# Group norm, projection and bf16 parts of the first convolutional block done batch by batch inside the first attention

**Profile.** One profiled execution on the slowest core, in us unless ns is written; L12 is line 12 of the kernel. 1 busy time (PEld: TensorE's weight loads), 2 busy tenths in 40 slices (PEclk: granted clock), 3 DMA queues, 4 the chain that ended last, 5 costly groups with the idle time before them and its releaser, 6 DMA issues. The chain is left out here.

```text
span 187.2 us, 3182 instructions
## 1 busy us (share of the span) xinstructions
PE 158.7 (85%) x1105; PEld 111.5 (60%) x1105; DVE 118.0 (63%) x371; ACT 69.6 (37%) x182; POOL 57.5 (31%) x93
## 2 busy tenths in 40 slices
PE   7999459689999998998679999899998958999920
PEld 2688249188889895774235544456874435776520
DVE  2157669268679797446454278468574798745474
ACT  2462021114453445531546323576325203552130
POOL 6056094056655764415300037300015120000030
PEclk9999855769999999999999999999999999999995
DMA  6980002845550000283000000000000000000002
GB/s 156 383 345 16 0 0 56 177 131 132 112 130 0 5 2 4 58 209 141 4 0 0 0 0 0 2 4 0 2 0 0 4 0 0 0 0 0 4 0 56
DMA packets 6505, 9.97 MB, mean 53 GB/s; under 512 B 2767, under 2 KB 5016, under 8 KB 6106
## 3 DMA queue, kind: packets, MB, share of 16 engines
q1 hardware_dynamic: 6080, 9.29, 17.4%
q10 hardware_dynamic: 410, 0.48, 1.0%
HBM read 8.46 MB, written 1.31 MB: 52 GB/s over the span
## 5 line engine op out<-in xcount | busy, mean ns | idle before, releaser
L457 PE MATMUL bank<-onesb 128*128 128x512 bf16 x141 | 36.9, 407 | 1.0 <-DVE onesb L1131 1.0
L416 POOL TENSOR_TENSOR half_mem<-identb,nm 128x256 bf16<-128x256 bf16 x32 | 19.5, 613 | 20.1 <-DVE nm L1202 19.6
L457 PEld LDWEIGHTS bank<-onesb 128*128 128x128 bf16 x141 | 14.0, 105 | 16.5 <-issue 3.8
L1202 DVE TENSOR_REDUCE nm<-bank 128x2 bf16<-128x352 f32 x32 | 16.5, 517 | 9.3 <-PE bank L573 8.8
L969 ACT ACTIVATE mid_mem<-mid_mem 128x352 f32<-128x352 f32 x20 | 9.9, 497 | 21.9 <-DVE mid_mem L1213 21.9
L571 PE MATMUL bank<-stack_mem 72*128 72x176 bf16 x64 | 13.2, 250 | 2.0 <-DMA stack_mem<-q_parts 1.7
L591 PE MATMUL bank<-stack_mem 72*128 72x176 bf16 x64 | 14.2, 247 | 0.0
L597 PE MATMUL bank<-half_mem,onesb 128*128 128x176 bf16 x64 | 13.9, 244 | 0.0
L573 PE MATMUL bank<-half_mem,identb 128*128 128x176 bf16 x64 | 13.2, 249 | 0.0
L448 POOL TENSOR_TENSOR mid_mem<-mid_mem,bias_mem 128x256 f32<-128x256 f32 x2 | 1.6, 817 | 28.8 <-DVE mid_mem L1531 28.8
L1213 DVE TENSOR_TENSOR mid_mem<-bank,bias_mem 128x352 f32<-128x352 f32 x20 | 10.2, 513 | 0.1
(11 more groups left out here) (273 smaller groups left out, 362.7 us busy)
## 6 DMA issues: line engine op xcount, KB each, us to landing
bias_mem<-bias_q SPq DMA_DIRECT2D x1, 1408.0 KB, 8.4
bias_mem<-bias_k SPq DMA_DIRECT2D x1, 1408.0 KB, 11.7
stack_mem<-q_parts SPq DMA_DIRECT2D x11, 96.0 KB
mid_mem<-w SPq DMA_DIRECT2D x1, 1024.0 KB, 7.1
stack_mem<-k_parts SPq DMA_DIRECT2D x10, 96.0 KB
mid_mem<-w2b SPq DMA_DIRECT2D x1, 512.0 KB, 7.8
q_parts<-half_mem SPq DMA_DIRECT2D x4, 96.0 KB, 2.8
WAs<-wa SPq DMA_DIRECT2D x1, 382.1 KB
```

The lines of the kernel that those rows point to most:

```text
L416: pool.tensor_tensor(diag1[:, b % 2, h, :].rearrange("p (q k) -> p q k", q=TB), identb[:, :].unsqueeze(1).to_broadcast([P, TB, P]), nm1[:, ...
L457: pe.matmul(idle[:, :].rearrange("p (k q) -> p k q", k=4), onesb[:, :], onesb[:, :].unsqueeze(1).to_broadcast([P, 4, P]), start=True, stop ...
L1202: dve.tensor_reduce(nm1[:, n // NH, n % NH, :], bank[n % 2][:, 0:TB * SPAN].rearrange("p (q k) -> p q k", q=TB), AX.X, ALU.max, negate=Tru ...
```

**Timings so far.**

| stretch of the profile, us | what runs | PE busy, us | granted clock of TensorE |
|---|---|---|---|
| 0.00 to 13.30 | loads, scores and values of the first attention | 12.15 | 1.00 |
| 13.30 to 20.00 | rest of the first attention | 6.24 | 1.00 |
| 20.00 to 25.70 | group norm | 0.79 | 0.66 |
| 25.70 to 29.20 | projection of queries and keys | 3.48 | 0.50 |
| 29.20 to 37.70 | values, filler matmuls, stacks landing | 6.76 | 0.63 |
| 37.70 to 64.00 | head steps of the second attention | 25.91 | 0.94 |

**Task.**

```python
x = _L0_conv_ref(x, ...)                      # one-head attention over 256 tokens, plus x
x = x + _L1_conv_ref(_gn(x), ...)             # group norm (32 groups of 2 channels), then 8-head
                                              # attention in 7x7 neighbourhoods with a bias table
t = _to_tokens(x)
t = t + _L2_attn_ref(_ln_t(t))
t = t + _L2_ffn_ref(_ln_t(t), ...)            # top 2 of 8 experts for each image
t = t + _L3_attn_ref(_ln_t(t), ...)
t = t + _L3_ffn_ref(_ln_t(t), ...)            # top 1 of 8 experts for each token, with a capacity

def _gn(v, G=32, eps=1e-05):
    B_, H_, W_, C_ = v.shape
    g = v.reshape(B_, H_, W_, G, C_ // G)
    m = jnp.mean(g, axis=(1, 2, 4), keepdims=True)
    s = jnp.var(g, axis=(1, 2, 4), keepdims=True)
    return ((g - m) / jnp.sqrt(s + eps)).reshape(v.shape)
```

**Patch.**

- The group norm is done for each batch by itself. The turned X1 goes to banks 0 and 1, the small group sums to free columns of the same bank. The square of the mean is added before the group sum; a second small matmul with a negated matrix gives minus the mean, and the epsilon comes in as a 65th row. GpSimd takes four powers on one column each, between its casts of the bias table, which now begin behind the first of them.
- ScalarE normalises all four batches and makes the high bf16 parts straight from the PSUM banks; VectorE makes the two lower parts. The copies of the turned probabilities S_PT move from VectorE to ScalarE.
- The steps of the four batches are interleaved in a fixed order on TensorE, ScalarE and VectorE, as the lists of calls show. The value projection stays behind the last batch, and so do the eight filler matmuls.
- Queries and keys have one tensor in DRAM. A batch has two stores (two parts, then three, on 128 rows), both from the SP queue, where it had three. ScalarE issues its three loads of batch 0 between the high part of batch 2 and the normalisation of batch 3.
- In the later layer norms the variance plus epsilon, and the negated mean where ScalarE normalises, move from GpSimd to VectorE. The power, and the offset for ScalarE, stay on GpSimd.

```diff
@@ -87,8 +87,7 @@
-        q_parts = nc.dram_tensor("q_parts", (B, 3, C, N), BF16, kind="Internal").ap()
-        k_parts = nc.dram_tensor("k_parts", (B, 5, C, N), BF16, kind="Internal").ap()
+        qk_parts = nc.dram_tensor("qk_parts", (B, 5, 2 * C, N), BF16, kind="Internal").ap()
         W8 = sb("W8", [D0, 2 * C1])
...
@@ -288,32 +287,20 @@
-        def store(queue, b, target, source, parts):
-            queue.wait_ge(sem("qk_part"), 3 * b + parts)
-            queue.dma_start(target.rearrange("i r n -> r i n"), source[:, 0:parts, b * N:b * N + N]) \
+        def store_parts(queue, b, parts, at):
+            queue.wait_ge(sem("qk_part"), 2 * b + parts - 1)
+            queue.dma_start(qk_parts[b, at:at + parts].rearrange("i r n -> r i n"), part[:, 0:parts, b * N:b * N + N]) \
                 .then_inc(sem(f"parts_stored{b}"), 16)
...
         def load_stack(queue, b, pieces):
-            queue.wait_ge(sem(f"parts_stored{b}"), 3 * 16)
+            queue.wait_ge(sem(f"parts_stored{b}"), 2 * 16)
             for kind, piece in pieces:
...
+                side, stack = (0, QS) if kind == "queries" else (1, KSt)
+                first = 0 if kind == "queries" else piece
+                stack = stack[3 * HD * piece:3 * HD * piece + 3 * HD]
+                rows = qk_parts[b, first:first + 3].rearrange("i (d s h) n -> s (i d) (h n)", d=HD, s=2)[side]
+                queue.dma_start(stack[:, b, :, :].rearrange("r h n -> r (h n)"), rows) \
                     .then_inc(sem(f"stack_landed{b}"), 16)
         def final(sp):
...
@@ -333,13 +320,12 @@
             sp.dma_start(biasK[:, :, :], bias_k).then_inc(sem("biasK_landed"), 16)
             sp.dma_start(WAs[:, :], wa).then_inc(sem("wa_landed"), 16)
-            store_repeated(sp, 0)
-            store_queries(sp, 0)
+            store_parts(sp, 0, 2, 3)
+            store_parts(sp, 0, 3, 0)
             load_stack(sp, 0, [("keys", 1), ("queries", 0), ("queries", 1)])
             for b in range(1, B):
-                store_repeated(sp, b)
-                store_queries(sp, b)
-                store_keys(sp, b)
+                store_parts(sp, b, 2, 3)
+                store_parts(sp, b, 3, 0)
                 load_stack(sp, b, [(kind, piece) for piece in range(3) for kind in ("queries", "keys")])
             sp.wait_ge(sem("x2_done"), B)
             sp.dma_start(W2A[:, :, :], w2a).then_inc(sem("w2a_landed"), 16)
...
@@ -363,21 +350,28 @@
             pool.wait_ge(sem("biasQ_landed"), 16)
             pool.tensor_copy(biasQb[:, :, :], biasQ[:, :, :]).then_inc(sem("pool_const"), 1)
+            def group_rstd(b):
+                pool.wait_ge(sem("gn_v"), b + 1)
+                pool.tensor_tensor(gn_r[:, b:b + 1], gn_v[:, b:b + 1], mhalf[0:C, 0:1], ALU.pow) \
+                    .then_inc(sem("gn_rstd"), 1)
+            group_rstd(0)
             pool.wait_ge(sem("biasK_landed"), 16)
-            pool.wait_ge(sem("pool_const"), 7)
+            pool.wait_ge(sem("pool_const"), 9)
             some_heads = slice(PE_HEADS[0], NH, PE_HEADS[1] - PE_HEADS[0])
             pool.tensor_copy(bias_part[:, 0, :, :], biasK[:, some_heads, :]).then_inc(sem("bias_part"), 1)
             pool.wait_ge(sem("bias_part"), 1)
             pool.tensor_tensor(bias_rest[:, :, :], biasK[:, some_heads, :], bias_part[:, 0, :, :], ALU.subtract) \
                 .then_inc(sem("bias_part"), 1)
-            pool.wait_ge(sem("gn_step"), 2)
-            pool.tensor_tensor(gn_r[:, :], gn_v[:, :], mhalf[0:C, 0:B], ALU.pow).then_inc(sem("gn_rstd"), 1)
+            group_rstd(1)
             pool.wait_ge(sem("bias_part"), 2)
             pool.tensor_copy(bias_part[:, 1, :, :], bias_rest[:, :, :]).then_inc(sem("bias_part"), 1)
+            group_rstd(2)
             pool.wait_ge(sem("bias_part"), 3)
             pool.tensor_tensor(bias_part[:, 2, :, :], bias_rest[:, :, :], bias_part[:, 1, :, :], ALU.subtract) \
                 .then_inc(sem("bias_part"), 1)
+            group_rstd(3)
             for k, (tile, value) in enumerate([
                     (XN["a"][:, :, C:C1], 1.0), (XN["c"][:, :, C:C1], 1.0), (XF["a"][C:C1, :], 1.0),
                     (XF["b"][C:C1, :], 1.0),
...
@@ -391,21 +385,13 @@
                 n = LN_STEPS.index((s, half * T // 2, T // 2) if s != "a" else (s, TB * half, TB))
                 t = slice(LN_STEPS[n][1], LN_STEPS[n][1] + LN_STEPS[n][2])
-                pool.wait_ge(sem("ln_mv"), n + 1)
-                pool.tensor_scalar(ln_ve[s][:, t], ln_mv[s][:, t, 1], LN_EPS, None, ALU.add) \
-                    .then_inc(sem("ln_ve"), 1)
-                on_act = (s, half) in ON_ACT
-                if on_act:
-                    pool.tensor_scalar(ln_nm[s][:, t], ln_mv[s][:, t, 0], -1.0, None, ALU.mult) \
-                        .then_inc(sem("ln_nm"), 1)
                 pool.wait_ge(sem("ln_ve"), n + 1)
                 pool.tensor_tensor(ln_rs[s][:, t], ln_ve[s][:, t], mhalf[:, t], ALU.pow).then_inc(sem("ln_rs"), 1)
-                if on_act:
+                if (s, half) in ON_ACT:
                     pool.wait_ge(sem("ln_rs"), n + 1)
-                    pool.wait_ge(sem("ln_nm"), 2 * ON_ACT.index((s, half)) + 1)
+                    pool.wait_ge(sem("ln_nm"), ON_ACT.index((s, half)) + 1)
                     pool.tensor_tensor(ln_nb[s][:, t], ln_nm[s][:, t], ln_rs[s][:, t], ALU.mult) \
-                        .then_inc(sem("ln_nm"), 1)
+                        .then_inc(sem("ln_nb"), 1)
             for b in range(B):
...
@@ -494,63 +480,96 @@
                 pe.matmul(bank[b][0:C1, 0:N], A0[:, :], XT[:, b * N:b * N + N], start=True, stop=True) \
                     .then_inc(sem("g0_p"), 1)
...
+            def scores0(b):
+                pe.wait_ge(sem("g0"), b + 1)
+                if b >= 2:
+                    pe.wait_ge(sem("exp0"), 2 * (b - 1))
+                scores(b, G0, XT).then_inc(sem("s0"), 1)
+            def values0():
...
+            def turn_p0(b):
...
+            def attend0(b):
...
+            def turn_x1(b):
                 pe.wait_ge(sem("x1"), b + 1)
                 for q in range(TB):
-                    last = pe.transpose(bank[4 + b][0:C, q * P:q * P + P], X1[:, TB * b + q, :], ident)
+                    last = pe.transpose(bank[b % 2][0:C, q * P:q * P + P], X1[:, TB * b + q, :], ident)
                 last.then_inc(sem("x1t_p"), 1)
...
+            def pair(b):
+                pe.wait_ge(sem("gn_e"), b + 1)
                 if b == 0:
                     pe.wait_ge(sem("pool_const"), 5)
+                pe.matmul(bank[b % 2][0:C, N:N + 2], Cs[0:C1, CST["pair"]], gn_e[:, b, :], start=True, stop=True)
+                pe.matmul(bank[b % 2][0:C, N + 2:N + 3], Cs[0:C, CST["unpair"]], gn_e[0:C, b, 0:1],
+                          start=True, stop=True).then_inc(sem("gn_pair"), 1)
+            def project(b):
+                pe.wait_ge(sem("xn1"), b + 1)
+                if b == 0:
+                    pe.wait_ge(sem("pool_const"), 7)
                     pe.wait_ge(sem("scaled"), 2)
-                pe.matmul(bank[b][:, 0:N], W0s[:, W0["wqk1"]], XN1[:, b * N:b * N + N], start=True, stop=True) \
-                    .then_inc(sem("qk_p"), 1)
+                if b == 2:
+                    pe.wait_ge(sem("exp0"), 2 * B)
+                pe.matmul(bank[QK_BANK[b]][:, 0:N], W0s[:, W0["wqk1"]], XN1[:, b * N:b * N + N],
+                          start=True, stop=True).then_inc(sem("qk_p"), 1)
+            scores0(0)
+            values0()
+            turn_p0(0)
+            scores0(1)
+            attend0(0)
+            scores0(2)
+            turn_x1(0)
+            turn_p0(1)
+            scores0(3)
+            pair(0)
+            turn_p0(2)
+            attend0(1)
+            project(0)
+            turn_x1(1)
+            attend0(2)
+            turn_p0(3)
+            pair(1)
+            turn_x1(2)
+            attend0(3)
+            project(1)
+            pair(2)
+            turn_x1(3)
+            project(2)
+            pair(3)
+            project(3)
             for t in range(T):
-                last = pe.matmul(bank[4][:, t * C:t * C + C], XN1[:, t * P:t * P + P], W0s[:, W0["wv1"]],
+                last = pe.matmul(bank[7][:, t * C:t * C + C], XN1[:, t * P:t * P + P], W0s[:, W0["wv1"]],
                                  start=True, stop=True)
             last.then_inc(sem("v1_p"), 1)
...
@@ -923,37 +942,56 @@
                 .then_inc(sem("scaled"), 1)
             act.wait_ge(sem("w0_landed"), 16)
-            wq = W0s[:, W0["wqk1"].start:W0["wqk1"].start + C]
+            wq = W0s[:, W0["wqk1"]].rearrange("c (d s h) -> c d s h", d=HD, s=2)[:, :, 0, :]
             act.activation(wq, wq, ACT.Copy, scale=float(HD) ** -0.5).then_inc(sem("scaled"), 1)
             for b in range(B):
                 act.wait_ge(sem("g0_p"), b + 1)
                 act.activation(G0[:, b * N:b * N + N], bank[b][0:C1, 0:N], ACT.Copy).then_inc(sem("g0"), 1)
...
+            def exp0(b):
```

(195 more changed lines are left out.)

66 lines of the change are left out of this document (9 added, 57 removed).

**After the run.** The edit cost 2.5% of the run time.

The changed kernel is slower: median 194.76 us (193.99 to 200.91) against 190.47 us in the same session, a ratio of 1.0253 (95% interval 1.0204 to 1.0302), about 4.8 us. The profile spans 194.3 us against 187.2. That gap is larger than the measured one, since the profiled execution of before (189.13 us) was one of its fastest and that of after (196.04 us) one of its slower ones; positions inside the profiles are compared, times by the ratio.

The account below looks back on a forecast made before the run. The prediction took a serial chain from the first attention's last update through group norm, projection, parts, store and load to bind. Later head steps, clock and norm steps summed as 191.9 + 1.5 - 1.6 - 1.3 = 190.5 us, range 186.8 to 194.5.

Parts of the forecast that it names:

- The stacks no longer bind: Before the head steps: batch 0's parts end near 21 us, against 29.17 before, so TensorE's 1.74 us wait for stacks goes.
- A round lasts 4.5 us and the fourth projection ends near 34: Group norm and projection: VectorE waits for one batch's parts before the next; rounds about 4.5 us, fourth projection ends near 34.
- Head steps at 39.2, midway between low and full clock: Start of second attention: near 40.8 us at low clock, 37.5 at full; 39.2 taken, 1.5 later than before.
- 1.6 us back from the clock in the head steps: Head steps: entered without a gap, TensorE should mostly avoid the clock fall that cost 1.6 us before.
- 1.3 us from the small norm steps: Four later norms: taking small GpSimd steps of 0.23 us to VectorE saves 0.2 to 0.5 a norm, 1.3 in all.
- The strongest way to slower: Group norm: low clock up to 41, offsets waiting out GpSimd casts, head steps near 43, 196 us; slower by over 2% 0.13.

**Why the prediction was wrong.**

The forecast was 1.4 us less than the 191.9 us before; measured were 4.8 us more than before. The main cause: the group norm and projection of the four batches, now one round after another in the fixed orders of the engines, end too late. The fourth projection ended at 38.58 us instead of 29.50, TensorE still had 6.7 us of values and fillers to do behind it, and the second attention began at 45.09 us instead of 37.68. Two things stretched the rounds. GpSimd's casts of a bias table held VectorE's small offset instruction; with the four powers simply put ahead of the casts the kernel went from 1.0253 to 1.0099 times the time before. About a quarter of what that won up to the fourth projection (0.95 of 3.8 us) came by way of TensorE's clock, which then fell at 23.4 us instead of 18.6. And VectorE waited in its list for the bf16 parts of one batch before it took up the sums of the next; with that order turned around too, on VectorE, ScalarE and TensorE, it came to 1.0017 (0.9981 to 1.0053), no slower than before. The one store for queries and keys and the norm steps on VectorE were left in, so the loss does not need them as a cause. Nor are these two the only way to win time back: with both left as they were, three quarters of the value projection taken from behind the last batch brought 1.0112. What the low clock costs in the rounds by itself stays open, since no run kept it up.

Point by point:

- *The stacks no longer bind.* Right. The parts of batch 0 were ready at 21.52 us (forecast 21, before 29.17), and the value projection taken off the end of TensorE's list moved the start of the head steps from 45.09 to 42.49, to within 0.1 us of the time taken away. The early parts were not used early, though: ScalarE sent its three loads of batch 0 only at 33.97 us, since in its list they stand behind the high part of batch 2.
- *A round lasts 4.5 us and the fourth projection ends near 34.* The mechanism was right, VectorE waiting for the parts of one batch before the next; the size failed, and this is the step that sank the forecast. The starts of the projections lay 7.46, 6.63 and 4.65 us apart, 5.2 us more than three rounds of 4.5, and the end was 38.58. The hold by GpSimd makes 2.8 of the 5.2: 0.85 in the second offset and 1.98 in the third. Another 0.85, in the first offset, delayed the first projection. Without it the later two rounds last 4.65 us, so 4.5 was nearly right for them, though they ran at half clock. The first round is 2.1 us longer even without it: the values and transposes of the first attention were still to be done in it, and TensorE did them at half clock. In the run with the powers ahead of the casts, where the clock held for most of it, this round was 1.2 us longer than 4.5. The forecast gave all three rounds one length and had no term for the hold, though it named it as the way to slower.
- *Head steps at 39.2, midway between low and full clock.* Wrong by 5.9 us. 4.6 of it is the late fourth projection; the rest is the midway assumption: the granted clock was 0.50 over the whole stretch from 38.3 to 45.1 us, so values and fillers took 6.7 us. There was no ground for the middle: before the change the same work, 6.6 us, ran at the low clock almost to its end.
- *1.6 us back from the clock in the head steps.* The cause was right and the effect mostly lost. In the first 8 us of head steps the granted clock was 0.95 instead of 0.79. Up to the middle of the first later norm 1.4 us were won, 0.45 of them by the norm itself. But then the clock fell again, from 97 to 100.6 us, where it had not in the profile before, and up to the Gelu table 0.6 us was left. Profiles of nearly the same program differ in such dips, so this loss may belong to the execution and not to the change.
- *1.3 us from the small norm steps.* Mis-sized about twofold: 0.35 us over the stretch with three of the four norms behind one another, and 0.34 with the steps put back. The first norm, ahead of that stretch, gave 0.45 us, from the end of its moments to the start of its last half (1.85 us before, 1.40 after), or 0.3 with the steps put back. In the chain of the second of the three 0.6 us of GpSimd steps and hand-overs became 0.3 us of VectorE and one hand-over; in the other two it was the other half of the norm, on VectorE, that set the end.
- *The strongest way to slower* was what happened: the low clock up to the head steps, offsets waiting out GpSimd's casts, head steps near 43 us and 196 us in all; it came to 45.09 and 194.8. It had the mechanism and the size, and was given a chance of 0.13. The hold could have been read off a row at 24.10 us of the trace before (below) and put into the sum.

On the hold, the Trainium skill, page "SBUF — State Buffer", section "SBUF: two separate sides", says that VectorE and GpSimd share one port pair as an exclusive lock, held for a whole instruction, and that a VectorE instruction with two SBUF inputs contends only with a GpSimd instruction that reads SBUF. The trace agrees on both halves. The offset reads two SBUF tensors and took 1.00 and 2.13 us beside a cast and a subtraction. The kernel before already had such an offset, and it shows the other half too, beside memsets, which read nothing:

```profile
24.02 1.06 POOL L377 CAST bias_mem<-bias_mem 128x1056 bf16<-128x1056 f32 x1
24.10 1.00 DVE L1177 SCALAR_TENSOR_TENSOR gn_nb<-gn_g,gn_r 64x4 f32<-64x4 f32 x1 [1.13 <-POOL gn_r L375]
...
27.62 0.94 POOL L387 MEMSET XFa<- 1x1024 f32 x1
27.90 0.82 DVE L1196 CAST half_mem<-mid_mem 128x256 bf16<-128x256 f32 x1
28.62 0.98 POOL L387 MEMSET XFb<- 1x1024 f32 x1
```

The subtraction of two SBUF tensors that began at 28.75, inside the second memset, took 0.42 us, as long as with GpSimd idle (0.42 at 30.61). VectorE's casts are another matter: the one at 27.90, with a single input, took 0.82 us beside a memset, where the same cast took 0.29 at 31.73 with GpSimd idle.

**What to carry over.**

When stages that ran for all batches at once are threaded batch by batch through in-order engines, the last batch sets the end: write down the length of one round with every hand-over, and look in each engine's list for an instruction that waits for this batch while work of the next stands behind it. Keep long GpSimd instructions that read SBUF away from the moments at which VectorE has a small step on the chain. Moving the four powers ahead of them gave back more than half of the loss here. It was not free: the casts end later, one now holds the last offset, and where the head steps began at 39.05 us TensorE waited 1.0 us for GpSimd. Filling one wait (the stacks landing) gains only the wait, 1.7 us here, if the work that covers it is then all on the path.

**What the runs showed of the hardware.**

- A VectorE cast with one input was held as well, by a memset (0.82 us instead of 0.29) and by a subtraction. In the run with the parts behind the norm of the next batch one took 1.87 us beside a subtraction of 2.24.
- A wait for GpSimd's hold is counted in the duration of the VectorE instruction, not as idle time: the offsets show as 1.00 and 2.13 us long, and the list of waits gives for them only the 0.7 us up to the power.
- The clock of TensorE stayed low through stretches in which the profile has it busy without a gap. In the changed kernel TensorE was busy 7.90 of 9.90 us and then, after a sparse stretch, 6.80 of 6.80 us, all at a granted clock of 0.50. Without the fillers it was busy 3.40 of 3.40 and 6.97 of 7.00 us, at 0.50 and 0.51. In the changed kernel it had fallen at 18.6 us, though TensorE had been busy 3.93 of the 4.70 us from 13.3 to 18.0.
- The same program has executions 2 us apart by this clock: those of the changed kernel lie at 194.0 to 194.5 us with a mean granted clock of 0.915 to 0.916, and at 195.9 to 196.1 with 0.899 to 0.902; one lies between, at 195.0 with 0.908. One place where profiles differ in this way is behind the wait of 2.1 us for the first one-hot of the last block. The first 15 matmuls there took 4.74 us in the profile of the changed kernel, 4.03 in the one of the changed kernel with only the norm steps put back, and 4.04 in that before.
